# An expert FFN's down product made from high parts and rests, its weights split tile by tile, and the loop over row tiles turned by one gate product

### What is the reference?

```python
probs = sigmoid(einsum('bsh,eh->bse', x, router_w) + routing_bias)
scores, indices = top_k(probs, 2); scores = scores / sum(scores)
g = silu(einsum('th,ehi->tei', xf, gate_w))
u = einsum('th,ehi->tei', xf, up_w)
combined = einsum('tei,eih,te->th', g * u, down_w, w)
return shared + combined
```

### What was edited?

The down product is now also a sum of three `float32r` products for each of its four chunks: high hidden by high weights, high hidden by the rest of the weights, rest of the hidden by high weights. ScalarE makes the high part of the turned hidden rows (in place of VectorE's copy), and VectorE their rest. The down weights (128x1024 for a tile) are split for each tile anew: ScalarE copies the high part for tile i+2 after it has weighed tile i, and VectorE makes the rest for tile i+1. There are two buffers of each part. TensorE reads the expert's number of tile i+2 ahead of down(i), and its loop body is turned: gate(i+2) ends step i, where before gate(i+1) began it. The buffers of the SiLU and of the hidden rows are now single. Declarations of semaphores are left out below.

```diff
@@ -132,8 +132,20 @@
         work = [(0, sb("work0", [P, 1024]))]
         with nc.sbuf_tensor("work1", [P, 3072], F32) as work1:
             work.append((1024, work1))
+
+        down_high, down_rest = [], []
+        with ExitStack() as for_experts:
+            def sb_here(name, shape, dt=F32R):
+                return for_experts.enter_context(nc.sbuf_tensor(name, shape, dt))
+
+            ex_act, ex_hid = sb_here("ex_act", [P, I], F32), sb_here("ex_hid", [P, I], F32)
+            down_high.append(sb_here("down_high0", [P, IC * D]))
+            hidT_high, hidT_rest = sb_here("hidT_high", [P, IC, P]), sb_here("hidT_rest", [P, IC, P])
         sh_high = sb("sh_high", [P, 2, DC * I], F32R)
         feat_high = sb("feat_high", [P, DC, S], F32R)
+        with ExitStack() as for_experts:
+            down_high.append(sb_here("down_high1", [P, IC * D]))
+            down_rest += [sb_here(f"down_rest{par}", [P, IC * D]) for par in range(2)]
         work.append((4096, sb("work2", [P, 4096])))
 
         def view(at, *shape):
@@ -175,9 +187,7 @@
         free, free_rank = sb("free", [P, 2, E]), sb("free_rank", [P, 2, E])
         pad_token, number16 = sb("pad_token", [P, E]), sb("number16", [P, 2], BF16)
         pad_part, index = sb("pad_part", [P, RING]), sb("index", [P, RING], I32)
-        ex_act, ex_hid = view(1024, 2, I), view(2048, 2, I)
-        ex_hidT = view(3072, IC, P)
-        ex_y = view(6656, 2, D)
+        ex_y = sh_act[1].rearrange("p (a d) -> p a d", a=2)
 
         st0, mv0, rs0 = sb("st0", [P, QT, 6]), sb("mv0", [P, QT, 2]), sb("rs0", [P, QT])
         st1, mv1, rs1 = sb("st1", [P, QT, 6]), sb("mv1", [P, QT, 2]), sb("rs1", [P, QT])
...
@@ -596,10 +608,21 @@
             weights_high(E - 2)
             rows_copy(0, 0)
             rows_copy(1, 1)
-            act.wait_ge(s_raw[E - 1], 32)
-            def silu(i, par):
+            def silu(i, par, begun=True):
                 act.wait_ge(s_eg, i + 1)
-                nc.scalar.activation(ex_act[:, par, :], bank[1 + par][:, :], ACT.Silu).then_inc(s_eact, 1)
+                if begun:
+                    act.wait_ge(s_ehid, i)
+                nc.scalar.activation(ex_act[:, :], bank[1 + par][:, :], ACT.Silu).then_inc(s_eact, 1)
+
+            def hiddenT_high(i):
+                act.wait_ge(s_ehT, i + 1)
+                nc.scalar.activation(hidT_high[:, :, :], bank[5][:, :].rearrange("p (a b) -> p a b", a=IC),
+                                     ACT.Copy).then_inc(s_ehTc, 1)
+
+            def down_high_of(i, par):
+
+                e = act.value_load(tile_exp[0:1, bass.ds(i, 1)], min_val=0, max_val=E - 1)
+                nc.scalar.activation(down_high[par][:, :], ew_down[:, e, :], ACT.Copy).then_inc(s_dh, 1)
 
             def weigh(i, r, begun):
                 par = r % 2
@@ -609,22 +632,37 @@
                 nc.scalar.activation(ex_y[:, par, :], bank[6 + par][:, 0:D], ACT.Copy,
                                      scale=slot_row[r][:, D + 1:D + 2]).then_inc(s_ey, 1)
 
-            silu(0, 0)
-
-            def step(j, r, last, begun=True):
+            silu(0, 0, False)
+            act.wait_ge(s_texp, 1)
+            act.wait_ge(s_dn, 16 * (E - 1))
+            down_high_of(0, 0)
+            down_high_of(1, 1)
+
+            def step(j, r, last, begun=True, piece=None):
                 i = RING * j + r
                 par = r % 2
                 if last >= 1:
                     silu(i + 1, 1 - par)
+                hiddenT_high(i)
                 if last >= 2:
                     rows_copy(i + 2, par)
+                if piece is not None:
+                    last_weights_high(piece)
                 weigh(i, r, begun)
+                if last >= 2:
+                    down_high_of(i + 2, par)
 
             for r in range(RING):
-                step(0, r, 2, r >= 2)
-                if r < IC:
-                    last_weights_high(r)
-            with act.Fori(1, SLOT_TILES // RING) as j:
+                if r == 0:
+                    act.wait_ge(s_raw[E - 1], 32)
+                step(0, r, 2, r >= 2, r if r < IC else None)
+
+            without_last = (LAST_FROM - 2) // RING
+            with act.Fori(1, without_last) as j:
+                for r in range(RING):
+                    step(j, r, 2)
+            act.wait_ge(s_dn_last, 16)
+            with act.Fori(without_last, SLOT_TILES // RING) as j:
                 for r in range(RING):
                     step(j, r, 2)
             for i in range(SLOT_TILES // RING * RING, SLOT_TILES):
@@ -988,16 +1026,25 @@
             def hidden(i, par):
                 dve.wait_ge(s_eact, i + 1)
                 dve.wait_ge(s_eu, i + 1)
-                tt(ex_hid[:, par, :], ex_act[:, par, :], bank[3 + par][:, :], ALU.mult).then_inc(s_ehid, 1)
-
-            def hiddenT(i):
-                dve.wait_ge(s_ehT, i + 1)
-                nc.vector.tensor_copy(ex_hidT, bank[5][:, :].rearrange("p (a b) -> p a b", a=IC)).then_inc(s_ehTc, 1)
+                tt(ex_hid[:, :], ex_act[:, :], bank[3 + par][:, :], ALU.mult).then_inc(s_ehid, 1)
+
+            def hiddenT_rest(i):
+                dve.wait_ge(s_ehTc, i + 1)
+                tt(hidT_rest[:, :, :], bank[5][:, :].rearrange("p (a b) -> p a b", a=IC), hidT_high[:, :, :],
+                   ALU.subtract).then_inc(s_ehTr, 1)
+
+            def expert_of(i):
+                return dve.value_load(tile_exp[0:1, bass.ds(i, 1)], min_val=0, max_val=E - 1)
+
+            def down_rest_of(i, par):
+                e = expert_of(i)
+                dve.wait_ge(s_dh, i + 1)
+                tt(down_rest[par][:, :], ew_down[:, e, :], down_high[par][:, :], ALU.subtract).then_inc(s_dr, 1)
 
             def index_of(i, r):
 
 
-                e = dve.value_load(tile_exp[0:1, bass.ds(i, 1)], min_val=0, max_val=E - 1)
+                e = expert_of(i)
                 number = slot_row[r][:, D:D + 1]
                 nc.vector.scalar_tensor_tensor(out=pad_part[:, r:r + 1], in0=number, scalar=0.0,
                                                in1=pad_token[:, bass.ds(e, 1)], op0=ALU.is_lt,
@@ -1008,7 +1055,9 @@
 
             def step(j, r, last):
                 i, par = RING * j + r, r % 2
-                hiddenT(i)
+                if last >= 1:
+                    down_rest_of(i + 1, 1 - par)
+                hiddenT_rest(i)
                 if last >= 2:
                     rows_rest(i + 2, par)
                 if last >= 1:
@@ -1018,6 +1067,7 @@
             dve.wait_ge(s_texp, 1)
             dve.wait_ge(s_pad, 1)
             hidden(0, 0)
+            down_rest_of(0, 0)
             for r in range(RING):
                 step(0, r, 2)
                 if r < IC:
@@ -1309,14 +1359,24 @@
             def hidden_turn(i, par):
                 pe.wait_ge(s_ehid, i + 1)
                 for c in range(IC):
-                    ins = nc.tensor.transpose(bank[5][:, c * P:(c + 1) * P], ex_hid[:, par, c * P:(c + 1) * P], ident[:, :])
+                    ins = nc.tensor.transpose(bank[5][:, c * P:(c + 1) * P], ex_hid[:, c * P:(c + 1) * P], ident[:, :])
                 ins.then_inc(s_ehT, 1)
 
-            def down(i, par, e):
+            def down(i, par):
+                def chunk_of(w, c):
+                    return w[:, c * D:(c + 1) * D]
+
+                y = bank[6 + par][:, 0:D]
                 pe.wait_ge(s_ehTc, i + 1)
+                pe.wait_ge(s_dr, i + 1)
                 pe.wait_ge(s_ey, i + 1)
-                sum_over(bank[6 + par][:, 0:D], [(ex_hidT[:, c, :], ew_down[:, e, c * D:(c + 1) * D])
-                                                 for c in range(IC)]).then_inc(s_ed, 1)
+                for c in range(IC):
+                    for n, w in enumerate((down_high[par], down_rest[par])):
+                        mm(y, hidT_high[:, c, :], chunk_of(w, c), start=(c == n == 0), stop=False)
+                pe.wait_ge(s_ehTr, i + 1)
+                for c in range(IC):
+                    ins = mm(y, hidT_rest[:, c, :], chunk_of(down_high[par], c), start=False, stop=(c == IC - 1))
+                ins.then_inc(s_ed, 1)
 
             shared(0, False, range(3, IC))
             for t in range(1, B):
@@ -1330,37 +1390,41 @@
             up(0, e)
 
             pe.wait_ge(s_x3, NT)
-
-            def step(j, r, last, first=False):
+            e = expert_of(1)
+            gate(1, 1, e)
+
+            def step(j, r, last, e):
+
                 i = RING * j + r
                 par = r % 2
-                if last >= 1:
-                    e_next = expert_of(i + 1)
-                    gate(i + 1, 1 - par, e_next)
-                e = expert_of(i)
                 if last >= 2:
                     rows_turn(j + (r + 2) // RING, (r + 2) % RING)
                 hidden_turn(i, par)
                 if last >= 1:
-                    up(1 - par, e_next)
-                if first:
-                    pe.wait_ge(s_dn, 16 * (E - 1))
-                down(i, par, e)
-
-
-            without_last = (LAST_FROM - 1) // RING
```

(28 more changed lines are left out.)

### What did one profiled run look like?

The page is one execution under the profiler, slowest core; times in us unless marked ns, Lnnn a source line. Parts: engine busy times, 40 slices in busy tenths (PEclk is TensorE's granted clock), DMA queues, the critical chain, the costliest instruction groups (busy, mean ns, idle before and its releaser), DMA issues.

```text
span 449.1 us, 6769 instructions
## 1 busy us (share of the span) xinstructions
PE 423.4 (94%) x2000; PEld 335.1 (75%) x2001; DVE 238.7 (53%) x642; ACT 153.0 (34%) x289; POOL 132.2 (29%) x126
## 2 busy tenths in 40 slices
PE   3998999899999999999999999999999999999991
PEld 3786755567777778787878888888888888888870
DVE  4477765398777748439573544333444333444340
ACT  3112334565555561514243322223222223222220
POOL 3032333011110102788700432223322223322232
PEclk9999999999999999999999999999999999999996
DMA  7999520000000091525564333233233333233222
GB/s 235 384 326 271 192 95 0 20 12 18 13 18 6 1 351 37 189 84 169 194 194 172 48 51 56 48 50 57 48 51 55 47 52 54 47 51 54 35 25 23
DMA packets 37272, 43.04 MB, mean 96 GB/s; under 512 B 3329, under 2 KB 30593, under 8 KB 37249
## 3 DMA queue, kind: packets, MB, share of 16 engines
q1 hardware_dynamic: 29952, 33.39, 24.0%
q0 software_dynamic: 7152, 9.34, 12.8%
q10 hardware_dynamic: 144, 0.00, 0.0%
HBM read 26.14 MB, written 16.59 MB: 95 GB/s over the span
## 4 chain that ended last, share of the span: by engine, by line
PE 59%; issue 20%; POOL 10%; DVE 6%; DMA 2%; ACT 2%; POOLq 1%; SPq 0%; DVEq 0%
PE bank L1037 50%; POOL slot_in L440 8%; PE bank L1312 4%; PE bank L1291 2%; PE bank L1219 2%; PE bank L1044 1%; POOL rs L405 1%; DVE st L645 1%; DMA x<-in_x 1%; DMA slot_in<-rows_all,slot 1%; ACT L567 1%; DVE work L682 0%; DVE work L846 0%; DMA work<-slot_in 0%; DVE work L658 0%
## 5 line engine op out<-in xcount | busy, mean ns | idle before, releaser
L450 POOL DMA_INDIRECT out<-work,index x39 | 61.9, 1586 | 155.7 <-ACT work L609 153.2
L1037 PE MATMUL bank<-ew_down,work 128*128 x312 | 73.8, 379 | 0.9 <-DVE work L995 0.9
L995 DVE COPY work<-bank 128x512 f32<-128x512 f32 x39 | 27.0, 691 | 85.5 <-PE bank L1312 85.5
L1037 PE MATMUL bank<-ew_high,row_high 128*128 x156 | 71.7, 460 | 0.0
L1037 PEld LDWEIGHTS bank<-ew_down,work 128*128 128x128 f32 x312 | 59.0, 189 | 10.6 <-issue 1.1
L1037 PE MATMUL bank<-ew_high,row_rest 128*128 x156 | 61.9, 396 | 0.0
L1037 PE MATMUL bank<-ew_rest,row_high 128*128 x156 | 61.5, 394 | 0.0
L609 ACT ACTIVATE work<-bank,work 128x256 f32<-128x256 f32 x39 | 18.5, 474 | 115.8 <-PE bank L1037 106.8
L405 POOL TENSOR_TENSOR rs<-mv,minus_half 128x1 f32<-128x1 f32 (+1 forms) x24 | 17.9, 747 | 107.6 <-DVE mv L653 107.6
L440 POOL DMA_INDIRECT slot_in<-rows_all,slot x32 | 39.4, 1232 | 26.1 <-DVE rows_all L913 16.7
L991 DVE TENSOR_TENSOR work<-work,bank 128x512 f32<-128x512 f32 x39 | 26.8, 687 | 19.3 <-PE bank L1037 19.3
(11 more groups left out here) (163 smaller groups left out, 655.7 us busy)
## 6 DMA issues: line engine op xcount, KB each, us to landing
slot_in<-pad_row SPq DMA_DIRECT2D x1, 5031.0 KB, 28.4
work<-slot_in SPq DMA_DIRECT2D x39, 129.0 KB, 2.1
ew_gu<-in_gate_w SPq DMA_DIRECT2D x8, 512.0 KB, 8.7
ew_gu<-in_up_w SPq DMA_DIRECT2D x8, 512.0 KB, 9.4
ew_down<-in_down_w SPq DMA_DIRECT2D x8, 512.0 KB, 4.4
x<-in_x SPq DMA_DIRECT2D x4, 512.0 KB, 7.9
out<-x SPq DMA_DIRECT2D x4, 512.0 KB, 3.3
ctx_late<-in_ctxT SPq DMA_DIRECT2D x3, 512.0 KB, 8.4
```

The source lines that it names most:

```text
L450: nc.gpsimd.indirect_dma_start(out=sums, out_offset=bass.IndirectOffsetOnAxis(ap=index[:, r:r + 1], axis=0), in_=ex_y[:, r % 2, :], in_off ...
L995: nc.vector.tensor_copy(ex_hidT, bank[5][:, :].rearrange("p (a b) -> p a b", a=IC)).then_inc(s_ehTc, 1)
L1037: ins = mm(dst, lhsT, rhs, start=(n == 0), stop=(n == len(pairs) - 1))
```

### What were the times without the change?

| what | before |
|---|---|
| time, median of 3 runs | 451.08 us (450.92 to 452.42) |
| the profiled execution | 450.89 us, span 449.1 us, mean granted clock 0.992 |
| busy share of the span | PE 94%, PEld 75%, DVE 53%, ACT 34%, POOL 29% |
| 380 to 420 us of the span (steady loop) | PE 40.00 of 40 us busy, DVE 15.90, ACT 10.33, POOL 12.40; granted clock 1.00 |
| VectorE, copy of the turned hidden rows (L995), 128x512 | 691 ns, 39 times |
| VectorE, gate by up (L991), 128x512 | 687 ns, 39 times |
| VectorE, rest of the rows (L957), 128x256 | 414 ns, 39 times |
| VectorE, value minus high part, 128x1024 (L825) | 1218 ns, 4 times |
| the indirect DMA that adds to the output | issue 1550 ns, median 3.8 us to landing, 39 times |
| last instruction's start | L450 at 441.40 us of the span |

### Did it help?

The edit saved 2.2% of the run time.

The changed kernel takes 441.56 us (median of 4 runs, 441.33 to 441.98) against 451.22 us (450.92 to 452.42, 4 runs). The ratio is 0.9782, 95% interval 0.9768 to 0.9795.

The account below looks back on a forecast made before the run. The prediction took TensorE's stream alone to bound the expert loop: 38 tiles x 0.28 us = 10.6 us off 451.1, less a little at the loop's start, gives 440.5 us, range 436 to 446.

Parts of the forecast that it names:

- TensorE's stream alone sets the loop's pace: Expert loop: PE busy without a gap, 5.17 us a tile; the change saves 0.2 to 0.4 us a tile, likeliest 0.28.
- eight passes at 0.22 us from the spacing of the loads: Down product before the change: weight loads spaced 0.22 us, so eight float32 passes take about 1.73 us a tile.
- 0.11 us plus up to 0.02 for twelve passes: Down product after the change: 256 columns stream in about 0.11 us plus overhead; twelve passes cost 1.32 to 1.5 us.
- a weight load shown with 0.19 us need not hold up a pass of 0.11 us: Down product's new passes: loads before 8 columns are spaced 0.11 us though shown as 0.19, so they need not delay passes.
- The way in which the time could have ended slower: Down product: 256 columns cannot hide a full 0.19 us load; twelve passes take 2.28 us, 472 us in all; slower 0.07.
- the 1.65 us of new ScalarE work and VectorE's new 1.2 us fit beside the stream: Expert loop: ScalarE about 3.1 us in 4.9, VectorE about 3.3; tightest chain some 3.2 under 3.44, 0.2 to 0.3 spare.
- The order of TensorE's products stays cyclically the same, so turning the loop brings nothing by itself: TensorE's expert loop: starting it one gate product later leaves the cyclic product order unchanged, so it gains nothing by itself.
- Less a little at the loop's start: Start of the expert loop: a small unsized loss taken off the 10.6 us gain in the sum.

### Why was the prediction right in its time and missed one part of the change?

The kernel went from 451.22 to 441.56 us. The main cause of this gain is the shorter stream of the down product on TensorE, and it is shown. In the steady loop TensorE's products follow each other without a wait, before (5.17 us a tile) and after (4.87 us). Twelve float32r passes of 256 columns follow each other every 0.118 us and take 1.42 us, where eight float32 passes took about 1.73 us. With all of the change kept and only the passes back in float32, the kernel took 452.5 us, no less than the 451.8 us of the kernel before on the same chip, and its loop, from the first adding DMA to the last, 195.10 us against 195.12.

Point by point:

- That TensorE's stream alone sets the loop's pace held for the change as a whole: 0.28 us a tile was forecast, 0.295 was measured over 38 tiles, 11.2 us. The working had two small slips: eight passes at 0.22 us from the spacing of the loads come to 1.75 us and not 1.73 (the passes themselves do take 1.73, from 346.50 to 348.23 us), and 0.11 us plus up to 0.02 for twelve passes ends at 1.56 us and not at 1.5.
- That a weight load shown with 0.19 us need not hold up a pass of 0.11 us held: the loads in front of the new passes are shown with 0.188 us and yet follow each other every 0.118 us. The way in which the time could have ended slower, 2.28 us for twelve passes and 472 us in all, did not come. The Trainium skill, page "TensorE: Matmul & The Clock Gate", section "LDWEIGHTS (loading the stationary operand)", puts a load at its columns / 1.2, by which 128 columns take an estimated 107 ns. The loads in front of only 8 moving columns, which follow each other every 0.11 us in the trace, agree with it; the 0.118 us here is no test of it, since 256 moving columns take about as long.
- That the 1.65 us of new ScalarE work and VectorE's new 1.2 us fit beside the stream held: the high hidden rows came 0.42 us ahead of the pass that uses them (0.19 us ahead of its weight load), where 0.2 to 0.3 us had been forecast. The tightest work was another: with four of the twelve passes left out, these high rows still came in time, and TensorE waited for what VectorE makes behind the high weights, the rests of the weights, of the hidden rows and of the rows. The adding DMA had 0.35 us or more to spare there.
- "The order of TensorE's products stays cyclically the same, so turning the loop brings nothing by itself" was the step that failed. Taken by itself, beside the float32 product, it is true: 452.1 us, ratio 1.001. But with the split of the down product kept and TensorE's loop as before the kernel took 447.2 us and not 441.6. The order of the products is the same, the order of the sequencer's work is not. A read of the expert's number into a register, some 0.7 us from its first register instruction to the end of its check, stood behind the wait for the hidden rows' rest and ahead of gate. Under 1.7 us of float32 passes it was hidden; under four passes of 0.118 us that are left behind that wait it is not. The read moved ahead of the down product, and the turned loop that moves the first one of each pass as well, save 5.5 us from first to last tile. The forecast time contained these 5.5 us without a reason for them, since it took TensorE's loop to have no gaps after the change too.
- "Less a little at the loop's start" had no size in the sum (451.1 - 10.6 is already 440.5), and it was 1.66 us in the profiled execution. Of it 0.2 us arise in the first tile of the loop. ScalarE now copies the first high weights ahead of it and waits 1.18 us for their load. In six profiled kernels with the new copies this wait was 0.97 to 2.38 us, and the first tile took 0 to 1.3 us longer than before, so this part belongs to the change. The rest arises in the first 17 us of the span, in work that the diff does not touch: the first rows come in 0.31 us later (VectorE's first statistics at 4.69, not 4.38 us), and TensorE's clock reaches its upper level at 14.81 us, not at 12.18. Until then float32 passes of 256 columns follow each other every 0.43 us, afterwards every 0.22, and a group of eight takes 3.62 us in place of 2.56. This is not bound to the change: with the split, the turned loop and only the read left late the clock rose at 12.15 us, and the group took 2.53 us. Why it rises sooner in one execution than in another stays open.

In the time (440.5 us forecast, 441.56 measured) the step on the turned loop does not show, because the change contains what the split needed. Had only the split been made, the same reasoning would have forecast the same time, and 447.2 us lie outside its range of 436 to 446.

The first twelve tiles of the kernel with the split alone lose nothing, and the traces show why. There the tile's index is fixed in the program; the hidden rows' rest is ready 0.42 us after the down product begins and the read is checked at 1.05 us, in time. Later the index is a register: ScalarE's and VectorE's work ends at 0.59 us (in every other tile), the read takes 0.10 us longer to begin, its check comes at 1.32 us, and gate is 0.27 us late. With four of the twelve passes left out, the kernel took 428.5 us and not the 423 that the shorter stream alone would give: in every other tile gate waited there 0.2 us for VectorE's rest of the rows, and each turn of the loop cost some 0.5 us more. What that kernel would take with less work on VectorE was not measured.

### What carries over to other kernels?

Where TensorE's stream has no gap, price a change by the distance between starts of its passes, and take the number for the new shape from the nearest shape in the same trace, not from busy times or the length of weight loads. Then look at what stands in the sequencer's program between the last wait and the next product: a register read of 0.7 us that long products hid shows up as soon as the products behind that wait become short. Put such a read ahead of the wait, and carry its value over the loop's turn.

### What did the runs show of the hardware that was not expected?

A read of a number from on-chip memory into one of TensorE's registers takes 0.30 us at the median, with its register work and check about 0.7 us (340.50 to 341.19 us in the kernel with the split alone), and it holds back what follows while products that were issued earlier go on. The profile shows it only as 0.2 us of "issue" in front of a weight load, where 0.3 us were lost, and TensorE's busy time hardly tells of it: from 340 to 380 us of that kernel TensorE is shown busy for 39.55 of 40 us, while its tiles lost about 1.5 us there.

Passes of 512 float32r columns follow each other every 0.23 us and those of 256 every 0.118 us, both close to their columns at 2.4 GHz (0.213 and 0.107 us) plus 0.01 to 0.02. The Trainium skill, page "TensorE: Matmul & The Clock Gate", section "Back-to-back issue gap", gives 131 ns as sustained for 512 columns and N / 2.4 + 2.5 ns for an isolated product. For float32r the trace agrees with the second form (estimates 216 and 109 ns) far better than with the first.

TensorE's clock was at its lower level for the first 12 to 15 us of every profiled execution: the first record of the granted clock begins at 12.15 to 14.95 us in the eight profiled kernels, always with the full level, and the spacing of float32 passes of 256 columns falls from 0.43 to 0.22 us at that time (turns of 128 columns, 0.11 us apart in the loop, are 0.21 us apart ahead of it). Ahead of the rise TensorE had worked on transposes and passes without a longer idle stretch since 9.0 to 9.4 us, with the same code in all eight. The same group of eight passes took 2.53 us in the kernel with the earliest rise and 3.62 us in the two with the latest, 1.1 us that have nothing to do with what is compared, in a view that prints a granted clock of 1.00 for both.
